# Sharing the weight blocks of a prefix pass and the main pass of three gated projections

## The diff under test

The prefix work and the own work of a block column can now share their weight blocks. Columns 0 to 3 run the prefix alone, with two tiles of own x normalized beside each. Columns 4 to 15 load f, zg and z once and run three prefix tiles and then six own tiles on them (f, f, zg, z, zg, z). At the end columns 0 to 3 load their blocks a second time and run the own tiles. Own tiles wait for tile 3 or tile 7 of x by their half. The second place: the output stage of the second half uses two quarters of `xstage` and the two `evst` buffers in place of four quarters of `xstage`.

```diff
-    def trio_phase(prefix):
-        tcs = [slice(0, PRE)] if prefix else [slice(0, 512), slice(512, 1024)]
-        for ks in range(KS):
-            wjf, wvf = load_wblock(d_wf[ks], KD)
...
+    def trio_ks(ks, do_pre, do_own, w0, w1):
+        wjf, wvf = load_wblock(d_wf[ks], KD)
+        wjzg, wvzg = load_wblock(d_wzg[ks], KD)
+        wjz, wvz = load_wblock(d_wz[ks], KD)
+        mvf_last, mvzg_last, mvz_last = None, None, None
+        if do_pre:
+            qf, mvf = mm_tile(
+                lambda k, wjf=wjf: wb[wjf][:, k, :],
+                lambda k: xn_fm[:, k, 0:PRE],
+                [wvf, (s_ev, p1_done)], n_out=PRE)
...
+            qzg, mvzg = mm_tile(
+                lambda k, wjzg=wjzg: wb[wjzg][:, k, :],
+                lambda k: xn_fm[:, k, 0:PRE], [wvzg], n_out=PRE)
...
+            qz, mvz = mm_tile(
+                lambda k, wjz=wjz: wb[wjz][:, k, :],
+                lambda k: xn_fm[:, k, 0:PRE], [wvz], n_out=PRE)
...
+            scan_done_ks[ks] = s_ev.n
+        if do_own:
+            sdk = scan_done_ks[ks]
+            for tc, sl in enumerate([slice(0, 512), slice(512, 1024)]):
+                qf, mvf = mm_tile(
+                    lambda k, wjf=wjf: wb[wjf][:, k, :],
+                    lambda k, sl=sl: xlnfm[:, k, sl],
+                    [wvf, (s_ev, w0 if tc == 0 else w1)])
...
+            for tc, sl in enumerate([slice(0, 512), slice(512, 1024)]):
+                jz = 1 - tc
+                wv_a1 = (s_ev, w0 if tc == 0 else w1)
+                qzg, mvzg = mm_tile(
+                    lambda k, wjzg=wjzg: wb[wjzg][:, k, :],
+                    lambda k, sl=sl: xlnfm[:, k, sl], [wvzg, wv_a1])
...
+                qz, mvz = mm_tile(
                     lambda k, wjz=wjz: wb[wjz][:, k, :],
+                    lambda k, sl=sl: xlnfm[:, k, sl], [wvz, wv_a1])
...
+        wb_consumed(wjf, s_mm, mvf_last)
+        wb_consumed(wjzg, s_mm, mvzg_last)
+        wb_consumed(wjz, s_mm, mvz_last)
...
     a1_driver = RmsDriver(d_x, xlnfm, ntt=NTT)
-    trio_phase(prefix=True)
+    for ks in range(4):
+        trio_ks(ks, True, False, 0, 0)
+        a1_driver.step()
+        a1_driver.step()
+    a1_final = a1_driver.finish()
+    a1_t3 = a1_driver.tile_done[3]
+    a1_t7 = a1_driver.tile_done[7]
+    for ks in range(4, KS):
+        trio_ks(ks, True, True, a1_t3, a1_t7)
...
-    a1_done[0] = a1_driver.finish()
+    for ks in range(4):
+        trio_ks(ks, False, True, a1_final, a1_final)
...
-    trio_phase(prefix=False)
...
         for c in range(4):
-            qs = qst[c]
-            reg = xstage[:, c * 512:(c + 1) * 512]
+            if tc == 1:
+                k = (j * 2 + c // 2) % 2
+                ch = c % 2
+                if k == 0:
+                    reg, key = xstage[:, ch * 512:(ch + 1) * 512], ("x", ch)
+                else:
+                    reg, key = evst[ch][:], ("e", ch)
+            else:
+                ch = c
+                reg, key = xstage[:, c * 512:(c + 1) * 512], ("x", c)
+            qs = qst.get(key)
```

More of the change, by code:

```diff
@@ L217, in __init__ @@
             self.done_val = 0
+            self.tile_done = []
         def step(self):
@@ L263, in _emit_rms_tr @@
             drv.done_val = s_ev.n
+        drv.tile_done.append(drv.done_val)
         rms_xnbuf_free[tt % 2] = (s_mm, s_mm.n)
@@ L391, in build_program @@
     p1_done = RmsDriver(d_xp, xn_fm, ntt=PRE // 128).finish()
-    def trio_phase(prefix):
-        tcs = [slice(0, PRE)] if prefix else [slice(0, 512), slice(512, 1024)]
-        for ks in range(KS):
-            wjf, wvf = load_wblock(d_wf[ks], KD)
-            f_evac_val = None
-            for tc, sl in enumerate(tcs):
-                src_fm = xn_fm if prefix else xlnfm
-                qf, mvf = mm_tile(
[L401 to L407, removed]
+    scan_done_ks = {}
@@ new lines, in trio_ks, with sec_f, sec_zg, sec_z @@
+    def trio_ks(ks, do_pre, do_own, w0, w1):
[8 more added lines that the diff above has]
+                [wvf, (s_ev, p1_done)], n_out=PRE)
+            mvf_last = mvf
+            def sec_f(sc, qf=qf, mvf=mvf, ks=ks):
+                W.wait(sc, "scalar", s_mm, mvf)
+                sc.activation(
+                    fbuf[:, ks, 0:PRE], psA[:, qf, 0:PRE], AF.Sigmoid,
+                    bias=fbv[:, ks:ks + 1],
+                ).then_inc(s_ea.h, 1)
+            block.scalar(sec_f)
+            s_ea.n += 1
+            free_psA[qf] = (s_ea, s_ea.n)
+            f_evac_val = s_ea.n
+            qzg, mvzg = mm_tile(
+                lambda k, wjzg=wjzg: wb[wjzg][:, k, :],
+                lambda k: xn_fm[:, k, 0:PRE], [wvzg], n_out=PRE)
+            mvzg_last = mvzg
+            fz = free_zgsig[0]
+            def sec_zg(sc, qzg=qzg, mvzg=mvzg, fz=fz):
+                W.wait(sc, "scalar", s_mm, mvzg)
+                if fz is not None:
+                    W.wait(sc, "scalar", fz[0], fz[1])
+                sc.activation(zgsig[0][:, 0:PRE], psA[:, qzg, 0:PRE], AF.Sigmoid).then_inc(s_ea.h, 1)
+            block.scalar(sec_zg)
+            s_ea.n += 1
+            free_psA[qzg] = (s_ea, s_ea.n)
+            zgv = s_ea.n
+            qz, mvz = mm_tile(
+                lambda k, wjz=wjz: wb[wjz][:, k, :],
+                lambda k: xn_fm[:, k, 0:PRE], [wvz], n_out=PRE)
+            mvz_last = mvz
+            def sec_z(v, qz=qz, mvz=mvz, ks=ks, zgv=zgv):
+                W.wait(v, "vector", s_mm, mvz)
+                W.wait(v, "vector", s_ea, zgv)
+                v.tensor_mul(zbuf[:, ks, 0:PRE], psA[:, qz, 0:PRE], zgsig[0][:, 0:PRE]).then_inc(s_ev.h, 1)
+            block.vector(sec_z)
+            s_ev.n += 1
+            free_psA[qz] = (s_ev, s_ev.n)
+            free_zgsig[0] = (s_ev, s_ev.n)
+            zv = s_ev.n
+            sv = s_ev.n + 1
+            def sec_scan(v, ks=ks, f_evac_val=f_evac_val, sv=sv, zv=zv):
+                W.wait(v, "vector", s_ea, f_evac_val)
+                W.wait(v, "vector", s_ev, zv)
+                v.tensor_tensor_scan(
+                    hrot[0][:, 0:PRE], fbuf[:, ks, 0:PRE], zbuf[:, ks, 0:PRE],
+                    0.0, ALU.mult, ALU.add,
+                ).then_inc(s_ev.h, 1)
+                W.wait(v, "vector", s_ev, sv)
+                v.tensor_copy(carry[:, ks:ks + 1], hrot[0][:, PRE - 1:PRE]).then_inc(s_ev.h, 1)
+            block.vector(sec_scan)
+            s_ev.n += 2
+            scan_done_ks[ks] = s_ev.n
+        if do_own:
+            sdk = scan_done_ks[ks]
+            for tc, sl in enumerate([slice(0, 512), slice(512, 1024)]):
+                qf, mvf = mm_tile(
+                    lambda k, wjf=wjf: wb[wjf][:, k, :],
+                    lambda k, sl=sl: xlnfm[:, k, sl],
+                    [wvf, (s_ev, w0 if tc == 0 else w1)])
+                mvf_last = mvf
+                def sec_f2(sc, qf=qf, mvf=mvf, ks=ks, sl=sl, sdk=sdk):
@@ L408, in sec_f @@
                     W.wait(sc, "scalar", s_mm, mvf)
+                    W.wait(sc, "scalar", s_ev, sdk)
                     sc.activation(
-                        fbuf[:, ks, sl], psA[:, qf, 0:n_sl], AF.Sigmoid,
+                        fbuf[:, ks, sl], psA[:, qf, :], AF.Sigmoid,
                         bias=fbv[:, ks:ks + 1],
                     ).then_inc(s_ea.h, 1)
-                block.scalar(sec_f)
+                block.scalar(sec_f2)
                 s_ea.n += 1
                 free_psA[qf] = (s_ea, s_ea.n)
-                f_evac_val = s_ea.n
@@ L430, in trio_phase, with sec_zg2 @@
                 fz = free_zgsig[jz]
-                n_sl = sl.stop - sl.start
-                def sec_zg(sc, qzg=qzg, mvzg=mvzg, jz=jz, fz=fz, n_sl=n_sl):
+                def sec_zg2(sc, qzg=qzg, mvzg=mvzg, jz=jz, fz=fz):
                     W.wait(sc, "scalar", s_mm, mvzg)
@@ L435, in sec_zg, with sec_z2 @@
                         W.wait(sc, "scalar", fz[0], fz[1])
-                    sc.activation(zgsig[jz][:, 0:n_sl], psA[:, qzg, 0:n_sl], AF.Sigmoid).then_inc(s_ea.h, 1)
-                block.scalar(sec_zg)
+                    sc.activation(zgsig[jz][:], psA[:, qzg, :], AF.Sigmoid).then_inc(s_ea.h, 1)
+                block.scalar(sec_zg2)
                 s_ea.n += 1
                 free_psA[qzg] = (s_ea, s_ea.n)
[L440 to L446, removed]
+                zgv2 = s_ea.n
                 qz, mvz = mm_tile(
                     lambda k, wjz=wjz: wb[wjz][:, k, :],
[L449 to L454, removed]
+                    lambda k, sl=sl: xlnfm[:, k, sl], [wvz, wv_a1])
+                mvz_last = mvz
+                def sec_z2(v, qz=qz, mvz=mvz, jz=jz, ks=ks, sl=sl, zgv2=zgv2):
                     W.wait(v, "vector", s_mm, mvz)
-                    W.wait(v, "vector", s_ea, zgv)
-                    v.tensor_mul(zbuf[:, ks, sl], psA[:, qz, 0:n_sl], zgsig[jz][:, 0:n_sl]).then_inc(s_ev.h, 1)
-                block.vector(sec_z)
+                    W.wait(v, "vector", s_ea, zgv2)
+                    v.tensor_mul(zbuf[:, ks, sl], psA[:, qz, :], zgsig[jz][:]).then_inc(s_ev.h, 1)
```

(15 more changed lines are left out.)

## What the kernel has to compute

```python
xn = rmsnorm(x, rms_w)                                   # x: 4 x 2048 x 2048
ga = xn @ Wga.T ; gb = xn @ Wgb.T
f = sigmoid(xn @ Wf.T + Wf_b)                            # all weights here 2048 x 2048
z = (xn @ Wz.T) * sigmoid(xn @ Wzg.T)
h[t] = f[t] * h[t-1] + z[t]                              # linear scan over time, bf16
x = layernorm(x + (silu(ga) * gb * h) @ Wout.T + Wout_b + x)
g = x @ gate_w.T ; u = x @ up_w.T                        # 8 bit weights with scales, I = 8192
x = layernorm(x + (silu(g) * u) @ down_w.T)
```

## Where the time went without the edit

| what | us |
|---|---|
| time, median of 2 runs | 2359.99 (2358.41 to 2361.57) |
| the profiled execution: its time | 2362.91 |
| the profiled execution: its span, slowest core | 2361.3 (cores: 2331.5 to 2361.3) |
| TensorE busy | 2171.2 (92%) |
| chain that ended last: TensorE / DMA | 86% / 9% |
| busy TensorE and granted clock, 50 to 90 us | 23.14 of 40, clock 0.54 |
| the same, 160 to 190 us | 18.29 of 30, clock 0.50 |
| the same, 230 to 270 us | 40.00 of 40, clock 1.00 |
| busy share of the DMA engines in these three | 1.03, 1.04, 0.54 |

### Its profile

The page is one execution under the profiler, slowest core; times in us unless marked ns, Lnnn a source line. Parts: engine busy times, 40 slices in busy tenths (PEclk is TensorE's granted clock), DMA queues, the critical chain, the costliest instruction groups (busy, mean ns, idle before and its releaser), DMA issues.

```text
span 2361.3 us, 26769 instructions; the slowest of 8 cores (2331.5 to 2361.3 us)
## 1 busy us (share of the span) xinstructions
PE 2171.2 (92%) x10512; PEld 1041.1 (44%) x10512; DVE 620.3 (26%) x1451; ACT 297.1 (13%) x514; POOL 334.3 (14%) x565
## 2 busy tenths in 40 slices
PE   2558999999998995999999999999999999999994
PEld 2554444444443452444444444444444444444441
DVE  2420000003333225323232222222232322323322
ACT  2421111111001112110100100000101010101102
POOL 1111000000001000111111111111111111112211
PEclk8557999999999997999999998899999999999997
DMA  7997555555558431444444433344444444444643
GB/s 119 171 169 125 77 76 79 74 80 72 73 81 122 82 72 34 154 152 152 152 152 143 152 125 125 116 141 135 143 152 152 152 152 152 153 143 150 219 146 107
DMA packets 83483, 296.58 MB, mean 126 GB/s; under 512 B 10272, under 2 KB 10400, under 8 KB 83360
## 3 DMA queue, kind: packets, MB, share of 16 engines
q0 software_dynamic: 79760, 289.97, 49.5%
q1 hardware_dynamic: 3600, 4.91, 0.7%
HBM read 270.20 MB, written 8.39 MB: 118 GB/s over the span
## 4 chain that ended last, share of the span: by engine, by line
PE 86%; DMA 9%; DVE 2%; issue 2%; ACT 1%; SPq 0%; POOL 0%; DVEq 0%; POOLq 0%; ACTq 0%
PE psA L360 65%; PE psA L1007 20%; DMA wb<-wz 2%; DMA wb<-wzg 2%; DMA wb<-wf 1%; DMA ytm<-x_own 1%; DMA maskv_sb<-maskv 1%; DMA wb<-wo 1%; PE psT L953 1%; PE psT L667 1%; DMA wb<-wgu 0%; DMA out<-xstage 0%; PE psB L844 0%; DVE ytm L822 0%; ACT xn_fm L1085 0%
## 5 line engine op out<-in xcount | busy, mean ns | idle before, releaser
L360 PE MATMUL psA<-xn_fm,wb 128*128 128x512 bf16 (+1 forms) x4864 | 979.0, 369 | 94.1 <-DMA wb<-wf 22.1
L360 PEld LDWEIGHTS psA<-xn_fm,wb 128*128 128x128 bf16 x4864 | 478.0, 105 | 594.4 <-issue 117.1
L360 PE MATMUL psA<-xlnfm,wb 128*128 128x512 bf16 x2560 | 554.4, 380 | 1.2 <-DVE xlnfm L256 1.2
L360 PEld LDWEIGHTS psA<-xlnfm,wb 128*128 128x128 bf16 x2560 | 250.9, 98 | 304.5 <-issue 3.7
L379 POOL DMA_DIRECT2D wb<-wgu x256 | 160.1, 625 | 794.3 <-PE psA L360 736.7
L1007 PE MATMUL psA<-fbuf,wb 128*128 128x512 bf16 x1024 | 239.8, 395 | 3.5 <-DVE wb L980 3.5
L1007 PE MATMUL psA<-zbuf,wb 128*128 128x512 bf16 x1024 | 240.6, 396 | 0.0
L875 DVE TENSOR_SCALAR wb<-wb 128x2048 bf16<-128x2048 bf16 x128 | 90.5, 707 | 411.0 <-DMA wb<-wgu 411.0
L910 ACT ACTIVATE gasil<-psA,gscv 128x512 bf16<-128x512 f32 x128 | 87.9, 687 | 777.8 <-PE psA L360 769.8
L980 DVE TENSOR_SCALAR wb<-wb 128x2048 bf16<-128x2048 bf16 x128 | 88.7, 696 | 339.4 <-DMA wb<-wdn 339.3
L1007 PEld LDWEIGHTS psA<-zbuf,wb 128*128 128x128 bf16 x1024 | 103.5, 101 | 131.7 <-issue 46.8
(11 more groups left out here) (97 smaller groups left out, 640.0 us busy)
## 6 DMA issues: line engine op xcount, KB each, us to landing
wb<-wgu POOLq DMA_DIRECT2D x256, 512.0 KB, 3.6
wb<-wdn POOLq DMA_DIRECT2D x128, 512.0 KB, 3.5
wb<-wf POOLq DMA_DIRECT2D x32, 512.0 KB, 9.2
wb<-wzg POOLq DMA_DIRECT2D x32, 512.0 KB, 9.0
wb<-wz POOLq DMA_DIRECT2D x32, 512.0 KB, 9.6
ytm<-x_own POOLq DMA_DIRECT2D x16, 512.0 KB, 14.3
wb<-wga POOLq DMA_DIRECT2D x16, 512.0 KB, 5.9
wb<-wgb POOLq DMA_DIRECT2D x16, 512.0 KB, 6.5
```

Of the source, the lines that this page charges most:

```text
L360: ins = t.matmul(psA[:, q, 0:n_out], lhs_view(k), rhs_view(k), start=(k == 0), stop=(k == nk - 1))
```

## Forecast, written ahead of the run

The prediction took the prefix stage's loads as the limit where the change acts. 101 us won, less 38 us of moved prefix tiles and 14 us of z waits, saves 49 us: 2311 us, range 2290 to 2345 us.

## Measured

Change in run time: -3.2%.

| | before | after |
|---|---|---|
| time, median of repeated executions | 2361.22 us | 2277.77 us |
| ratio, 95% interval | 1 | 0.9683 (0.9627 to 0.9739) |
| profiled execution: time / span of the slowest core | 2362.91 / 2361.3 us | 2277.37 / 2275.8 us |
| spans of its eight cores | 2331.5 to 2361.3 us | 2259.4 to 2275.8 us |
| read from memory by the slowest core | 270.20 MB | 232.45 MB |

A forecast was written before the change was run, and what follows sets the result against it.

The forecast's parts named there:

- The stage that waits for loads ends at about 105 us: Prefix stage: shrinks from 16 block columns to four, freeing TensorE at about 105 us instead of 206, 101 us earlier.
- the 36 loads that fall away: Weight blocks of the prefix stage: the change removes 36 of 96 block loads, each about 3.15 us there.
- 38 us given back for 36 prefix tiles: Stage that TensorE fills: 36 prefix tiles moved into it at 1.05 us each cost 38 us.
- 14 us of waits for the z block: Shared block columns: z's load waits for zg's last use, some 1.3 us at each of 11 columns, 14 us.
- The output stage gives nothing: Output stage: as many buffers as before, so no gain.
- 49 us are saved off a time of 2360: Whole kernel: 101 - 38 - 14 = 49 us saved, giving 2311 us.
- The way in which it could have ended slower: First stages: x tiles every 12.58 us and z loads of 9.6 us give about 2383 us; chance of slower 0.06.

## Afterwards

### Why the time ended below the predicted range

The main cause of the gain: the prefix work of 12 of the 16 block columns was moved out of a stage in which TensorE waited for loads and into one in which TensorE itself is the limit. That brought the first activation of the gating stage from 544.5 to 487.1 us, 57.4 us earlier. It is shown by a kernel that also runs this prefix work between own tiles but loads every block for each use, 96 loads as before: it took 2261.3 to 2263.5 us where the kernel before took 2335.7 to 2337.4 us on the same chip, while a kernel with the tiles of x early and no such overlap stayed at 2335.9 us. The prediction forecast 2311 us with a low end of 2290; the median is 2277.77.

- **The stage that waits for loads ends at about 105 us: right.** The first prefix tile of the fifth column started at 104.2 us, against 206.2 us for the first own tile before. The prediction also named the 36 loads that fall away; its sum, rightly, has no term for them: with all of them put back and interleaved, the DMA engines' share in the stage went from 0.38 to 0.74 and TensorE still had no gap. What pays is where the loads stand.
- **38 us given back for 36 prefix tiles: too much.** The term took the bar of 1.05 us for a tile. Bars of neighbouring groups overlap: from start to start a tile of 16 matmuls takes 0.89 us (113.10 to 113.99 in the kernel that loads everything), and 36 of them 32 us. The Trainium skill, page "TensorE: Matmul & The Clock Gate", section "Back-to-back issue gap", gives N/2.4 + 2.5 ns at full clock as the gap of a matmul by itself, by which 16 of 128 columns would take an estimated 0.89 us, and about 81 ns for 128 columns in a sustained stream of weight loads and matmuls, an estimated 1.30 us for 16. The trace agrees with the first and not with the second, though here too each matmul has its own weight load (1666 weight loads to 1668 matmuls from 110 to 380 us).
- **14 us of waits for the z block: right in cause, a little large.** The eleven waits add up to 10.8 us. The load took 5.1 us (median) in this stage instead of 5.8. With both zg tiles ahead of both z tiles the waits were gone and the time was 2262.9 to 2264.9 us in three executions, about 11 us below the change.
- **The output stage gives nothing: right as far as it can be seen.** Without that part the time was 58.5 us below the kernel before on the same chip (2279.5 against 2338.0 us), and from the first output product to the end it was 24.3 us against 23.2 us with it.
- **49 us are saved off a time of 2360: this step failed.** The sizes above make the local gain 57.4 us instead of 49, 8 us; taken off 2360 that would have been 2303 us, still inside the range. What put the time outside it is the 2360 itself. In the profiled execution of the kernel before, cores 2, 3, 6 and 7 ran the feed-forward down stage from 1400 to 1555 us at a granted clock of 0.81, and lost 30 us to the others, which ended at 2331.5 to 2335.0 us. The prediction carried that stretch over to the kernel after, as if it were work; the profiled execution after the change doesn't have it. The cores' spans stood in the table before (2331.5 to 2361.3 us), and a look at the clock of each core would have told what the 30 us were. Taken from 2335 us, the time without the stretch, the predicted 49 us would have given 2286 us, and the 57.4 us 2278.

What isn't settled is whether the change makes the stretch at 0.81 rarer. The kernel before showed it or a time like it (2358 to 2366 us) in six of nine executions of one series, and in none of nine of the two later series (2335.7 to 2341.5 us). It turned up in two other kernels and in other stages: on two cores from 105 to 230 us in one with nearly the order of the change, and in one with nearly the order of before on two cores from 214 to 264 us and on two others from 2156 us to the end of their matmuls. So of the 85.5 us between the two profiled executions 57.4 are the change's, and 28 are the clock's; between executions without the stretch the difference is about 61 us (2335.7 against 2274.9 us, the medians of three and six), 2.6%.

The way in which it could have ended slower didn't come: the tiles of x took 15.5 us for two, not 12.58 us for each, and the z blocks landed in 5.1 us, not 9.6.

### What to carry to other kernels

Work whose loads are the limit is worth most under work that TensorE limits; whether the blocks are also shared mattered less here than where their loads stand (with both zg tiles ahead of both z tiles, 2262.9 to 2264.9 us shared against 2261.3 to 2263.5 us unshared). Where a block has several users, put them so that its buffer comes free in time for the next load: the order zg, z, zg, z cost 11 us. Price a term by the distance of starts, not by the length of a bar. And before a gain is taken off the measured time of the slowest core, see by its clock and by the other cores how much of that time is the kernel's.

### What the runs showed of the hardware

The granted clock has a level between its two, 1.2 and 2.4 GHz: stretches at 0.81 of full speed (about 1.95 GHz) of 50 to 175 us, with TensorE busy in them. They came on pairs of neighbouring cores: on 2 and 3 and on 6 and 7 at the same time in the kernel before (1395 to 1555 us), on 6 and 7 in the kernel with both zg tiles ahead of both z tiles (105 to 230 us), on 4 and 5 (214 to 264 us) and later on 6 and 7 (from 2156 us to the end of their matmuls) in the one with early tiles, while the rest of the cores did the same work at 1.00. The clock fell to 0.81 from 1.00 in some and rose to it from 0.50 in others. 32 matmuls of 512 columns took 8.40 us in it, from start to start, instead of 6.91.

The Trainium skill, page "TensorE: Matmul & The Clock Gate", section "Seeing it yourself", tells of a limiter of the current that takes a whole die to 13/16 of the clock once a third core of the die runs dense matmuls, and holds it there while the load lasts, so that one should reckon with 1.95 GHz for sustained dense work on all cores. The level agrees (13/16 is 0.81). The rest doesn't fit the traces: all eight cores ran dense matmuls after the change and were at 1.00 nearly throughout (mean clock 0.972 to 0.976), and where the level showed in a trace, it took two cores of a die at a time and not the other two, and mostly ended while they went on. What comes nearest to it is an execution of the kernel after of 2686.3 us, without a trace: cores 4 to 7 had a mean clock of 0.80 to 0.81 in it, and cores 0 to 3, with the same work, 0.97 to 0.98.

A second thing: where the prefix runs alone, TensorE is busy for little more than half of the time, the granted clock is 0.50 to 0.55 of full speed (160 to 190 us of the kernel before, 100 to 200 us of the one with early tiles), and the bar of a prefix tile is mostly 1.86 us; among own tiles, at full clock, it is 1.06 us.
